# Two gated cross-attention layers on one core: 64-row key blocks and a refitted order

## The chip, the core and the metric

The kernel runs on one core of one Trainium2 chip. Its engines are TensorE (PE, with its weight loads listed apart as PEld), VectorE (DVE), ScalarE (ACT), GpSimd (POOL) and SyncE (SP), and DMA queues that SP, ACT and POOL issue to. The metric is the device time in microseconds (us) of one execution. Three executions of the kernel before took 652.01, 653.55 and 655.19 us; the median is 653.55 us.

## What is computed

Sixteen batch items of 128 tokens by 256 features pass through two layers. Each layer adds a gated cross-attention and a gated feed-forward part to the stream (cut to what matters here):

```python
x = x + tanh(g_xattn[0]) * L0_xattn(layernorm(x), ctx, ctx, Wc, bc)   # 16 heads in 4 groups, head size 16
x = x + tanh(g_ffn[0])   * L0_ffn(layernorm(x), w_gate, w_up, w_down) # silu(gate)*up, best 2 of each 4 kept, down
x = x + tanh(g_xattn[1]) * L1_xattn(layernorm(x), ctx, ctx)           # 32 heads in 8 groups, head size 8
x = x + tanh(g_ffn[1])   * L1_ffn(layernorm(x), ...)                  # 8 experts, best 2, and a shared one
# attention: softmax(q @ k.T * scale) @ v, 4 query heads to each key group
# L1_ffn: scores = sqrt(softplus(x @ gate_w.T)); the two largest of scores + gate_b choose and weigh the experts
```

The keys and values of both layers come from the same context (128 rows of 64 numbers for each item).

## The kernel before

One **unit** is one layer of one item. The 32 units are numbered 0 to 31 in the order in which they run: first layer of items 0 to 3 (units 0 to 3), then second layer of item 0 and first layer of item 4 (units 4 and 5), and so on in such **pairs** up to unit 27, then the second layer of the last four items (units 28 to 31). Each unit has four parts on every engine: attention_1 (norm, queries, score maxima), attention_2 (scores again, softmax, values, for the first layer the projection), ffn_1 and ffn_2. Several units are under way at once. Each engine's program is one list: `merge` cuts the parts into steps at each `yield`, gives each step a number from the table `TIMES` (plus 20000 for each unit) and sorts. So the order of the steps on an engine is fixed by hand-set or fitted numbers, the same for all units of a layer, and an engine that waits for a semaphore holds all that stands behind it in its list. SP has no such table: it goes through the units in a loop, `norm_read`, `keys_read` of the unit before, `maxima`, `result` of three units before, each with its waits.

For exactness the float32 operands are split in a high and a low part (`_hi`, `_lo`), and a product is two or three matmuls into the same bank.

**First layer's attention.** The queries of the 4 groups lie in 32-row blocks: `q0a` holds high part (16 rows) and low part (16 rows), `q0b` holds the high part again (16 rows) and the negated maximum (one row). The keys stand against them in `k0a` (high, high) and `k0b` (low part, and a row of ones). Four PE transposes turn `q0a` (line 751, into QK[0]), four matmuls of 512 columns (line 790) give approximate scores, from which DVE takes each head's maximum (line 1093) into a column of `q0b`. Then four more transposes turn `q0b` with the maxima in it (into PV[0]), ACT copies the result to `qt` (line 652), and each group takes two matmuls of 512 columns, with `k0a` (line 819) and `k0b` (line 820). ACT's exp (line 659) follows.

**Second layer's attention.** With head size 8, high, low, high and the maximum fit into one 32-row block, so one matmul for each group does (line 822). The maxima stand in `mx`, are turned alone (line 806), copied by ACT to `mt` (line 654) and put into rows of `qt` by two DMAs that SP issues in `maxima` (line 385).

**Second layer's gate.** The router's 8 columns stand behind the shared expert's columns in `w13_r`. For each of two 128-row slices PE runs three matmuls: high tokens by 360 columns (line 908), high tokens by the gate's low part `gate_lo`, 8 columns (line 910), low tokens by 360 columns (line 912). ACT reads the sum (lines 690, 691), and a chain of small steps on ACT, POOL and DVE leads to the experts' weights.

**The start.** Items 0 and 1 get their first-layer keys straight from SBUF. For the others the split keys are written to DRAM, `kd0a` and `kd0b` for the first layer (lines 340, 342), `kd1` for the second (line 345), and read back item by item (`load_k0`, lines 306 and 308). All of these, and the load of `w_down` between them (line 343), are issued by SP in `stage_keys`, which then waits for `kd0`'s writes. POOL issues the load of the experts' weights, `load_w13` (line 564), after waiting for `w_up` to arrive. `up_lo` and `down_lo` are made by DVE (lines 1045 and 1054).

## Time and profile before

| | |
|---|---|
| median of three executions | 653.55 us |
| the profiled execution, first to last instruction | 650.6 us |
| PE busy | 583.8 us (90%) |
| DVE busy | 471.9 us (73%) |
| ACT busy | 436.7 us (67%) |
| POOL busy | 238.4 us (37%) |
| PE busy from 0 to 107.3 us | 65.81 of 107.3 us |
| PE busy from 107.3 to 538.4 us | 420.33 of 431.1 us |
| PE busy from 538.4 to 650.6 us | 97.62 of 112.2 us |

The profile lists every instruction of one execution with its start, its length, and, where its engine stood idle before it, the instruction or transfer that ended the idle time ("<-issue" where the profile shows none). Matmuls overlap each other in the engine, so what one costs in a full stream is the distance from its start to the next start, not its own length. 107.3 and 538.4 us are the starts of the maxima's transpose (line 806) of unit 4 and of unit 28: between them lie twelve pairs.

### The profile page before, as it was taken

The page shows a single profiled execution, that of the slowest core. Times are in us where ns is not written, and L with a number is a line of the kernel's source. Part 1 is how long each engine was busy: PE and PEld are TensorE (multiplying, and loading weights), DVE is VectorE, ACT ScalarE, POOL GpSimd, SP SyncE. Part 2 cuts the span into 40 slices and gives each one's busy share as a digit, 9 for nine tenths or more (in the row PEclk, how much of TensorE's full clock was granted, in tenths as well). Part 3 has the DMA queues.
Part 4 walks back from the last instruction along what each step waited for, and adds up shares of the span by engine and source line. Part 5 has one row for each costly group of instructions (what it writes and reads, how often), then busy time and mean ns, then how long its engine had stood idle before and what let it go on. Part 6 is the DMA issues. An engine that isn't in the chain of part 4 may idle for free.

```text
span 650.6 us, 10817 instructions
## 1 busy us (share of the span) xinstructions
PE 583.8 (90%) x3552; PEld 450.4 (69%) x3552; DVE 471.9 (73%) x1152; ACT 436.7 (67%) x812; POOL 238.4 (37%) x498
## 2 busy tenths in 40 slices
PE   2644788999999999999999999999999999999886
PEld 1222566777878777777878787777778786767675
DVE  5351878686969788796869697887969696966444
ACT  3251755677776877676777868776777778678952
POOL 4440435261534334251615343342515152341120
PEclk9965999999999999999999999999999999999999
DMA  5842006000000000000000000000000000000000
GB/s 169 334 152 74 8 17 109 18 10 17 15 22 9 22 14 20 8 18 17 18 19 16 19 9 22 14 19 9 19 8 11 8 11 10 10 8 2 10 8 17
DMA packets 24694, 21.44 MB, mean 33 GB/s; under 512 B 9872, under 2 KB 23680, under 8 KB 23744
## 3 DMA queue, kind: packets, MB, share of 16 engines
q1 hardware_dynamic: 22272, 15.14, 8.1%
q0 software_dynamic: 1888, 4.87, 2.5%
q10 hardware_dynamic: 480, 0.75, 0.5%
q8 instruction: 29, 0.48, 0.3%
q14 instruction: 25, 0.20, 0.1%
HBM read 12.61 MB, written 5.24 MB: 27 GB/s over the span
## 4 chain that ended last, share of the span: by engine, by line
PE 64%; ACT 13%; POOL 8%; DVE 7%; issue 7%; ACTq 0%; DVEq 0%; POOLq 0%
PE bank L743 12%; PE bank L751 12%; PE bank L746 11%; PE bank L790 7%; PE bank L833 7%; PE bank L745 5%; PE bank L822 4%; ACT L659 3%; POOL rt L549 3%; ACT pt L659 2%; ACT L697 2%; PE bank L819 2%; PE bank L820 2%; PE bank L912 1%; POOL a_rs L461 1%
## 5 line engine op out<-in xcount | busy, mean ns | idle before, releaser
L659 ACT ACTIVATE pt<-bank 128x512 f32<-128x512 f32 x192 | 109.3, 602 | 9.0 <-PE bank L822 5.5
L1093 DVE TENSOR_REDUCE mx<-bank 128x4 f32<-128x512 f32 x128 | 86.1, 684 | 8.3 <-PE bank L790 7.5
L708 ACT ACTIVATE ht_hi<-bank 128x512 fp32r<-128x512 f32 (+1 forms) x96 | 50.5, 543 | 61.4 <-PE bank L751 60.7
L743 PE MATMUL bank<-w_r,at_hi 128*128 128x352 f32 x256 | 88.3, 346 | 3.5 <-DVE work L1201 0.9
L458 POOL TENSOR_SCALAR a_ve<-a_mv 128x1 f32<-128x1 f32 x32 | 9.1, 284 | 216.0 <-DVE a_mv L1063 215.1
L746 PE MATMUL bank<-w_r,at_lo 128*128 128x352 f32 x256 | 82.2, 323 | 0.0
L1138 DVE SCALAR_TENSOR_TENSOR work<-bank,cw,work 128x176 f32<-128x176 f32 x128 | 45.3, 396 | 42.4 <-ACT work L725 28.4
L1232 DVE TENSOR_TENSOR ht_lo<-bank,ht_hi 128x512 fp32r<-128x512 f32 (+1 forms) x96 | 58.0, 618 | 18.4 <-ACT ht_hi L708 18.3
L1093 DVE TENSOR_REDUCE q0b<-bank 128x4 f32<-128x512 f32 x64 | 42.6, 688 | 36.6 <-PE bank L790 36.4
L822 PE MATMUL bank<-qt,k 128*128 128x512 f32 x128 | 54.1, 443 | 7.4 <-DMA qt<-mt 3.3
L743 PEld LDWEIGHTS bank<-w_r,at_hi 128*128 128x128 f32 x256 | 48.4, 189 | 15.4 <-DVE work L1201 5.8
L743 PE MATMUL bank<-up_hi,at_hi 128*128 128x512 f32 x128 | 55.5, 433 | 0.0
L751 PE MATMUL bank<-ident,work 128*128 128x128 f32 x336 | 50.5, 275 | 4.5 <-DVE work L1138 2.5
L790 PE MATMUL bank<-k,qt 128*128 128x512 f32 x128 | 49.6, 426 | 2.4 <-ACT qt L643 1.9
L745 PE MATMUL bank<-up_lo,at_hi 128*128 128x512 f32 x128 | 50.9, 397 | 0.0
L746 PE MATMUL bank<-up_hi,at_lo 128*128 128x512 f32 x128 | 50.7, 396 | 0.0
L743 PE MATMUL bank<-w_r,ht_hi 128*128 128x256 f32 x208 | 50.2, 281 | 0.0
L746 PE MATMUL bank<-w_r,ht_lo 128*128 128x256 f32 x208 | 49.9, 279 | 0.0
L833 PE MATMUL bank<-pt,v 128*32 128x512 f32 x384 | 49.6, 619 | 0.0
L746 PEld LDWEIGHTS bank<-w_r,at_lo 128*128 128x128 f32 x256 | 48.2, 188 | 1.9
L751 PEld LDWEIGHTS bank<-ident,work 128*128 128x128 f32 x336 | 40.2, 141 | 13.5 <-DVE work L1138 3.7
L517 POOL TENSOR_TENSOR work<-work,keep 128x512 f32<-128x512 f32 x32 | 37.3, 1166 | 25.0 <-DVE keep L1169 25.0
(163 smaller groups left out, 1540.0 us busy)
## 6 DMA issues: line engine op xcount, KB each, us to landing
w_r<-in_w POOLq DMA_DIRECT2D x1, 3168.0 KB, 11.1
x<-in_x SPq DMA_DIRECT2D x16, 128.0 KB, 2.1
work<-in_w_up SPq DMA_DIRECT2D x2, 1024.0 KB, 6.1
k<-kd SPq DMA_DIRECT2D x128, 12.0 KB
out<-y SPq DMA_DIRECT2D x16, 128.0 KB, 1.7
w_r<-in_w POOLq DMA_DIRECT2D x1, 1536.0 KB, 7.1
kd0a<-down_hi SPq DMA_DIRECT2D x2, 512.0 KB
pt<-in_w_down SPq DMA_DIRECT2D x1, 1024.0 KB, 22.4
```

Of the source, the lines that this page charges most:

```text
L659: act.activation(pt[:, g, :], PV[g % 2][:, :], ACT.Exp, scale=float(HD[L]) ** -0.5)\
L708: act.activation(ht_hi[:, 4 * t:4 * t + cols // P, :], DOWN[b][:, 0:cols].rearrange("p (k t) -> p k t", t=P), ACT.Copy)\
L743: pe.matmul(o, a_hi, w_hi, start=first, stop=False, skip_group_check=free)
L745: pe.matmul(o, a_hi, w_lo, start=False, stop=False, skip_group_check=free)
L746: return pe.matmul(o, a_lo, w_hi, start=False, stop=last, skip_group_check=free)
L751: last = pe.transpose(o[:, P * k:P * (k + 1)], src(k), ident[:, :])
L790: pe.matmul(QK[(1 + m) % 2][:, :], qt[b][:, t, P * j:P * (j + 1)], k_[:, 4 * t:4 * t + 4, :].rearrange("p g t -> p (g t)"), start=True, st ...
L822: last = pe.matmul(o, k1[c][:, g, :], qt[b][:, g // 4, :], start=True, stop=True)
L833: last = pe.matmul(PV[0][BLK * g:BLK * (g + 1), :], vv[:, 4 * t + g, :], pt[:, 4 * t + g, :], start=t == 0, stop=t == tiles - 1, skip_grou ...
L1093: dve.tensor_reduce(o, QK[(1 + m) % 2][:, :].rearrange("p (g t) -> p g t", t=T), AX.X, ALU.max, negate=True).then_inc(S["a_r"], step)
L1138: last = dve.scalar_tensor_tensor(out=hid[b][:, EI * e:EI * (e + 1)], in0=o[:, EI * k:EI * (k + 1)], scalar=cw[b][:, e:e + 1], in1=sg[b][: ...
L1232: dve.tensor_tensor(ht_lo[:, r, :], DOWN[b][:, 0:cols].rearrange("p (k t) -> p k t", t=P), ht_hi[:, r, :].bitcast(F32), ALU.subtract).then ...
```

## The change

- First layer's attention: the blocks are 64 rows, so high, low, high and the maximum (row 48) fit into one block, two groups side by side in 128 rows. `q0`, `k0` and `kd0` replace `q0a`/`q0b`, `k0a`/`k0b`, `kd0a`/`kd0b`. The scores for the maxima take eight matmuls of 256 columns in place of four of 512; the second scores one matmul of 512 columns for each group in place of two; the queries are turned in two times four transposes ahead of the maxima.
- The first layer's maxima now go the way of the second layer's: own tile `mx0`, one transpose (into QK[0] instead of PV[0], and as the last step of attention_1 on PE and ACT, for both layers), ACT's copy to one of two `mt`, two DMAs from SP into `qt`. `maxima` on SP runs for both layers.
- `load_k0` issues four transfers for an item in place of eight.
- Gate: `gate_lo` stands beside `gate_hi` in `w13_r`; one matmul of 368 columns replaces line 908 and line 910. The two halves of the logits are added by a new DVE step (`f_sum`), for which ACT now waits.
- Staging: `kd1`'s three writes and the load of `w_down` move from SP to POOL (`stage_keys_1`, `load_down`); `load_w13` stands later in POOL's list. Some clearing on POOL and one wait at the end of `late_constants` go.
- Order: all of `TIMES` is new, and a table `OWN` gives units 0 to 5 and 27 to 31 numbers of their own.

```diff
-        k0a = [sb(f"k0a_{s}", [P, G0, T], F32R) for s in range(2)]
-        k0b = [sb(f"k0b_{s}", [P, G0, T], F32R) for s in range(2)]
+        k0 = [sb(f"k0_{s}", [P, G0, T], F32R) for s in range(2)]
...
-        mt = sb("mt", [2 * 4 * HPG, P], F32R)
+        mt = [sb(f"mt{b}", [2 * 4 * HPG, P], F32R) for b in range(2)]
...
+                    own = OWN[name].get((n, h))
+                    steps += [(t, n, h, run) for t in own or [SLOT * n + t for t in TIMES[name][h, L]]]
... SP
             def load_k0(i, s):
                 for g in range(G0):
-                    sp.dma_start(k0a[s][BLK * g:BLK * (g + 1), g, :].bitcast(F32),
-                                 kd0a[g].rearrange("a d (b t) -> (a d) b t", t=T)[:, i, :]).then_inc(ld_k0[s], 16)
-                    sp.dma_start(k0b[s][BLK * g:BLK * g + HD0, g, :].bitcast(F32),
-                                 kd0b[g].rearrange("d (b t) -> d b t", t=T)[:, i, :]).then_inc(ld_k0[s], 16)
+                    r = BLK0 * (g % 2)
+                    sp.dma_start(k0[s][r:r + 3 * HD0, g, :].bitcast(F32),
+                                 kd0[g].rearrange("a d (b t) -> (a d) b t", t=T)[:, i, :]).then_inc(ld_k0[s], 16)
...
                 for a in range(2):
-                    sp.dma_start(kd0a[:, a], kh.bitcast(F32)).then_inc(S["scratch_k0"], 16)
+                    sp.dma_start(kd0[:, a], kh.bitcast(F32)).then_inc(S["scratch_k0"], 16)
                 sp.wait_ge(S["c_kl"], 2)
-                sp.dma_start(kd0b.rearrange("g d n -> (g d) n"), kl.bitcast(F32)).then_inc(S["scratch_k0"], 16)
-                sp.dma_start(down_raw, w_down.rearrange("(k p) n -> p k n", p=P)).then_inc(S["ld_down"], 16)
-                for a, part in enumerate((kh, kh, kl)):
-                    sp.dma_start(kd1[:, a], part.bitcast(F32)).then_inc(S["scratch_k1"], 16)
+                sp.dma_start(kd0[:, 2], kl.bitcast(F32)).then_inc(S["scratch_k0"], 16)
                 sp.wait_ge(S["scratch_k0"], 16 * 3)
...
             def maxima(L, i):
-                if L == 1:
-                    wait(sp, "a_mt", at[L, i])
...
+                n = at[L, i]
+                b = n % 2
+                wait(sp, "a_mt", n)
+                for t in range(2):
+                    w = HPG * G[L] // 2
+                    sp.dma_start(qt[b][3 * HD[L]:P:BLK0 if L == 0 else BLK, t, :].bitcast(F32),
+                                 mt[b][w * t:w * (t + 1), :].bitcast(F32)).then_inc(ld_m[b], 16)
... POOL
+            def stage_keys_1():
+                pool.wait_ge(S["c_kh"], 2)
+                pool.wait_ge(S["c_kl"], 2)
+                for a, part in enumerate((kh, kh, kl)):
+                    pool.dma_start(kd1[:, a], part.bitcast(F32)).then_inc(S["scratch_k1"], 16)
+                yield
+
+            def load_down():
+                pool.wait_ge(S["c_kl"], 2)
+                pool.dma_start(down_raw, w_down.rearrange("(k p) n -> p k n", p=P)).then_inc(S["ld_down"], 16)
+                yield
... ACT, end of attention_1
+                wait(act, "a_mt_ps", n)
+                w = HPG * G[L]
+                act.activation(mt[b][0:w, :], QK[0][0:w, 0:P], ACT.Copy).then_inc(S["a_mt"], 1)
... PE, attention_1
+                wait_before(pe, "a_mt", n)
...
-                    pe.matmul(QK[(1 + m) % 2][:, :], qt[b][:, t, P * j:P * (j + 1)],
-                              k_[:, 4 * t:4 * t + 4, :].rearrange("p g t -> p (g t)"), start=True, stop=True)\
-                      .then_inc(S["a_m"], step)
+                    o = QK[(1 + m) % 2]
+                    if L == 0:
+                        for u in range(2):
+                            last = pe.matmul(o[:, 2 * T * u:2 * T * (u + 1)], qt[b][:, u, P * j:P * (j + 1)],
+                                             k_[:, 2 * u:2 * u + 2, :].rearrange("p g t -> p (g t)"),
+                                             start=u == 0, stop=u == 1, skip_group_check=True)
... PE, attention_2
+                pe.wait_ge(ld_m[b], 32 * use(n))
...
-                        pe.matmul(o, k0a[c][:, g, :], qt[b][:, 0, :], start=True, stop=False)
-                        last = pe.matmul(o, k0b[c][:, g, :], qt[b][:, 1, :], start=False, stop=True)
...
+                    pe.matmul(PV[g % 2][:, :], k_[:, g, :], qt[b][:, g // (G[L] // 2), :], start=True, stop=True)\
+                      .then_inc(S["a_s"], step)
... PE, ffn_1 of the second layer
-                        pe.matmul(UP[0][:, 0:PAIR + E], at_hi[b][:, k, :], w13_r[:, k, c0:c0 + PAIR + E],
+                        pe.matmul(UP[0][:, 0:PAIR + 2 * E], at_hi[b][:, k, :], w13_r[:, k, c0:c0 + PAIR + 2 * E],
                                   start=k == 0, stop=False, skip_group_check=True)
-                        pe.matmul(UP[0][:, PAIR:PAIR + E], at_hi[b][:, k, :], gate_lo[:, k, :],
-                                  start=False, stop=False, skip_group_check=True)
... DVE, ffn_1 of the second layer
+                    wait(dve, "f_sh", i)
+                    parts = UP[0][:, PAIR:PAIR + 2 * E].rearrange("p (a e) -> p e a", a=2)
+                    dve.tensor_reduce(rt[:, 10, :], parts, AX.X, ALU.add).then_inc(S["f_sum"], 1)
```

What the new tables make of the lists, where it matters below. From here on `u13` means unit 13. On PE, for a first-layer unit such as u13: its maxima's transpose, then the two hidden transposes of u10 (8 transposes), two steps of u11's gate (6 matmuls of 512 columns), 4 transposes of u10, two steps of u11's up part (6 matmuls of 512), u10's down steps 11-0-1, 2-3 and 4-7 (18 matmuls of 256 columns), then u13's first second-score matmul. On ACT u13's copy to `mt` stands behind u10's copies of the turned hidden values, the first query copy of u14 and u11's abs. For a second-layer unit there are 14 matmuls of 352 columns and a transpose between its maxima's transpose and its first second-score matmul, where there were 12 and a transpose. At the start, DVE has `split_up` (the two subtractions of line 1045) between u0's `ao_lo` and the statistics of u2; POOL has `late_constants`, u1's low query part, `stage_keys_1`, `load_down`, u1's residual and values; `load_w13` follows u2's low query part.

## Rows read from the trace of the kernel before

**Rows 1.** Windows view; columns: stretch, length, busy time (instructions) by engine, clock, DMA.

```profile
107.30:538.40 431.10, 420.33 (x2637) 331.50 (x2635) 340.79 (x847) 315.14 (x595) 171.10 (x355) 1.00 0.05 15
0.00:107.30 107.30, 65.81 (x310) 43.45 (x311) 62.02 (x120) 46.68 (x75) 39.73 (x81) 0.89 0.45 131
538.40:650.60 112.20, 97.62 (x610) 75.45 (x609) 69.07 (x186) 74.88 (x143) 27.57 (x63) 1.00 0.03 9
...
45.40:57.40 12.00, 0.00 (x0) 0.01 (x1) 0.42 (x1) 0.39 (x1) 0.00 (x0) 0.50 0.39 141
62.00:101.50 39.50, 33.30 (x191) 24.76 (x190) 31.88 (x68) 25.12 (x41) 17.44 (x32) 1.00 0.06 14
```

**Rows 2.** Timeline of PE: the maxima's transposes of units 4 and 28.

```profile
107.29 0.27 PE L806 MATMUL bank<-ident,mx 128*32 128x128 f32 x1
...
538.35 0.28 PE L806 MATMUL bank<-ident,mx 128*32 128x128 f32 x1
```

**Rows 3.** Timeline of PE in one pair; columns: start, length, engine, line, operation.

```profile
313.08 0.40 PE L819 MATMUL bank<-qt,k0a 128*128 128x512 f32 x1
313.31 0.40 PE L820 MATMUL bank<-qt,k0b 128*128 128x512 f32 x1
...
316.95 0.17 PE L910 MATMUL bank<-gate_lo,at_hi 128*128 128x8 f32 x1
...
317.22 0.32 PE L908 MATMUL bank<-w_r,at_hi 128*128 128x360 f32 x1
...
322.98 0.28 PE L745 MATMUL bank<-down_lo,ht_hi 128*128 128x256 f32 x1
323.09 0.28 PE L746 MATMUL bank<-down_hi,ht_lo 128*128 128x256 f32 x1
323.25 0.28 PE L806 MATMUL bank<-ident,mx 128*32 128x128 f32 x1
323.29 0.41 PE L743 MATMUL bank<-w_r,at_hi 128*128 128x352 f32 x1
323.53 0.32 PE L746 MATMUL bank<-w_r,at_lo 128*128 128x352 f32 x1
323.69 0.32 PE L743 MATMUL bank<-w_r,at_hi 128*128 128x352 f32 x1
```

**Rows 4.** Timelines of PE, ACT and SP: hidden transposes, abs, and the maxima's hand-over.

```profile
303.94 1.03 PE L751 MATMUL bank<-ident,work 128*128 128x128 f32 x8
305.55 0.64 ACT L684 ACTIVATE work<-work 128x512 f32<-128x512 f32 x1
...
323.57 0.27 ACT L654 ACTIVATE mt<-bank 32x128 fp32r<-32x128 f32 x1
323.86 1.11 SPq L385 DMA_DIRECT2D qt<-mt  x2
326.19 0.73 PE L822 MATMUL bank<-qt,k 128*128 128x512 f32 x2 [0.26 <-DMA qt<-mt]
```

**Rows 5.** Timeline of the first 60 us; in brackets the idle time before and its end.

```profile
8.54 0.76 POOL L473 TENSOR_TENSOR q0a<-a_xn,q0a 128x256 f32<-128x256 f32 x1 [0.28 <-ACT q0a L627]
19.20 0.98 POOL L564 DMA_DIRECT2D w_r<-in_w  x1 [9.90 <-DMA work<-in_w_up]
25.66 17.25 SPq L345 DMA_DIRECT2D kd<-down_hi  x2
35.31 0.42 DVE L1060 BATCH_NORM_STATS2 a_stat<-x 128x6 f32<-128x256 f32 x1
38.00 4.99 DVE L1045 TENSOR_TENSOR up_lo<-work,up_hi 128x2048 fp32r<-128x2048 f32 x2
38.05 2.79 POOL L473 TENSOR_TENSOR q0a<-a_xn,q0a 128x256 f32<-128x256 f32 x1 [1.08 <-ACT q0a L627]
42.11 0.60 ACT L639 ACTIVATE qt<-bank 128x512 fp32r<-128x512 f32 x1 [1.21 <-PE bank L751]
57.42 1.19 PE L790 MATMUL bank<-k0a,qt 128*128 128x512 f32 x2 [12.04 <-issue]
```

**Rows 6.** Lines view of DVE: one of the small steps of the gate's chain.

```profile
L1218 DVE TENSOR_REDUCE rank<-cmp 128x8 f32<-128x128 bf16 x16 | 4.6, 286 | 0.5
```

More of the change, by code:

```diff
@@ L573, in load_w2 @@
                 yield
-            merge("Pool", (attention_1, attention_2, ffn_1, ffn_2), (one_hot_1, late_constants, load_w13, load_w2))
+            merge("Pool", (attention_1, attention_2, ffn_1, ffn_2), (one_hot_1, late_constants, stage_keys_1, load_down, load_w13, load_w2))
         @block.scalar
@@ L688, in ffn_1 @@
                     yield
-                    wait(act, "f_sh", i)
-                    act.activation(rt[:, 0, :], UP[0][:, PAIR:PAIR + E], ACT.Abs)
-                    act.activation(rt[:, 7, :], UP[0][:, PAIR:PAIR + E], ACT.Relu).then_inc(S["f_lg"], 1)
+                    wait(act, "f_sum", i)
+                    act.activation(rt[:, 0, :], rt[:, 10, :], ACT.Abs)
+                    act.activation(rt[:, 7, :], rt[:, 10, :], ACT.Relu).then_inc(S["f_lg"], 1)
                     yield
@@ L785, in attention_1 @@
                         wait(pe, "a_qt", n)
-                        if L == 1:
-                            wait(pe, "a_qt2", i)
+                        wait(pe, "a_qt2", n)
                     if m >= 2:
                         wait_part(pe, "a_r", n, step * (m - 1))
-                    pe.matmul(QK[(1 + m) % 2][:, :], qt[b][:, t, P * j:P * (j + 1)],
-                              k_[:, 4 * t:4 * t + 4, :].rearrange("p g t -> p (g t)"), start=True, stop=True)\
-                      .then_inc(S["a_m"], step)
+                    o = QK[(1 + m) % 2]
[4 more added lines that the diff above has]
+                                             start=u == 0, stop=u == 1, skip_group_check=True)
+                    else:
+                        last = pe.matmul(o[:, :], qt[b][:, t, P * j:P * (j + 1)],
+                                         k_[:, 4 * t:4 * t + 4, :].rearrange("p g t -> p (g t)"), start=True, stop=True)
+                    last.then_inc(S["a_m"], step)
+                yield
+                wait_part(pe, "a_r", n, 8)
+                w = HPG * G[L]
+                mx = mx0[:, :, :, :] if L == 0 else mx1[:, :, :, :]
+                pe.transpose(QK[0][0:w, 0:P], mx.rearrange("p t g j -> p (t g j)"), ident[:, :])\
+                  .then_inc(S["a_mt_ps"], 1)
             def attention_2(i, L):
@@ L888, in ffn_1 @@
                         yield
+                        if c == 0:
+                            wait(pe, "f_at_hi", n)
+                            wait(pe, "f_at_lo", n)
                         for b_, off, name in ((0, 0, "f_g"), (1, I0, "f_u")):
@@ L903, in ffn_1 @@
                     yield
+                    wait(pe, "f_at_hi", n)
+                    wait(pe, "f_at_lo", n)
                     c0 = 2 * E * EI
@@ L918, in ffn_1 @@
                     wait(pe, "f_hs", i)
-                    wait(pe, "f_lg", i)
+                    wait(pe, "f_sum", i)
                     yield from gate_or_up(UP[0], b, 0, 0, "f_g")
```

259 lines of the change are left out of this document (140 added, 119 removed), and 165 rows, old and new, of tables (OWN, TIMES).

## The prediction

> **What bounds the kernel now.** I read the windows view first, split where the work changes character, and then the timeline of one pair. Between unit 4 and unit 28 lie twelve pairs [rows 2]; they take (538.35 - 107.29)/12 = 35.92 us each, and TensorE is busy for 420.33 of those 431.1 us at full clock, while DVE, the next, is busy for 340.79 [rows 1]. So in this stretch TensorE's stream is the bound: an instruction taken out of it shortens the pair by its distance to the next start, and one that is off TensorE costs nothing unless it makes TensorE wait. The start is different: in the first 107.3 us TensorE works for 65.81 us, and one hole alone, 45.4 to 57.4 us, is empty [rows 1]. The end has 112.2 - 97.62 = 14.6 us of holes spread over many short waits [rows 1]. I therefore make three sums, and set them against the profiled 650.6 us; the median, 653.55, lies 2.95 above it, and I carry that difference over.
>
> **The pairs.** Each pair has one first-layer and one second-layer unit.
>
> Removed, first layer: four of the eight second-score matmuls. One costs 313.31 - 313.08 = 0.23 us in the stream [rows 3]: 4 x 0.23 = 0.92.
>
> Split, first layer: eight matmuls of 256 columns for four of 512. Matmuls of 256 columns with a fresh weight load each start 323.09 - 322.98 = 0.11 apart [rows 3], half of 0.23: nothing gained or lost. The eight query transposes were four and four before: nothing.
>
> Added, first layer: one transpose of the maxima. Around the one of the second layer the stream goes 323.09, 323.25, 323.29, 323.53, 323.69 [rows 3]: 0.16 to reach it where 0.11 is usual, 0.04 over it, and 0.24 for the next matmul where 0.16 is usual. Sum 0.05 + 0.04 + 0.08 = 0.17.
>
> Removed, second layer: the 8-column matmul, twice. From its start to the next but one it takes 317.22 - 316.95 = 0.27 with the matmul behind it [rows 3], which alone would take 0.16 (a 352-column one: 323.69 - 323.53). So 0.11 each, 0.22. The eight columns more in its neighbour are 8/352 of 0.16, nothing.
>
> Second-layer hand-over: two more matmuls (2 x 0.16) now cover it, against a wait of 0.26 here [rows 3, 4]: between 0 and 0.3, I take 0.1.
>
> Sum for a pair: -0.92 + 0.17 - 0.22 - 0.1 = -1.07; twelve pairs give -12.8, a new pair of 34.85 us. Bounds: without the 0.1 and with the transpose twice as dear -0.8 (-9.6); with all the wait gone -1.25 (-15).
>
> What has to stay hidden for this is the first layer's new way for the maxima: ACT's copy, SP's two DMAs, the landing. In the second layer it takes from the copy's start at 323.57 to the matmul at 326.19, 2.6 us [rows 4]. In ACT's new list the copy stands behind the hidden copies and u11's abs; here that abs ends at 305.55 + 0.64 = 306.19, 2.25 after the hidden transposes began at 303.94 [rows 4]. So the maxima are in `qt` about 4.9 us behind their transpose. TensorE's list has between the two 12 transposes, 12 matmuls of 512 and 18 of 256 columns: 1.0 for eight [rows 4], half of that for four, 12 x 0.23 and 18 x 0.11 [rows 3], together 6.2 us. Cover 6.2, need 4.9: I cost it at nothing; what it costs beyond 1.3 us of delay is the second rival. On SP two issues more (1.11 us [rows 4]) stand against four key loads fewer; behind the new wait for ACT's copy stand `result` of three units before and the next unit's loads, which are needed a unit later. TensorE's new wait for the copy before the next query transposes stands behind the second scores, which have waited for the DMA already, and DVE's for the transpose behind that: both nothing. ACT's copy (0.27 [rows 4]) and DVE's `f_sum` lie beside TensorE. `f_sum` is new in the gate's chain; the nearest row is a 0.286 us reduction [rows 6], and the chain is covered by twelve matmuls and more. ACT's steps of the chain stand behind its new wait. It counts only in the last unit.
>
> **The start.** Unit 2's first score matmul comes at 57.42 after 12.04 us of idling with no engine named [rows 5]; its queries were ready at 42.11 + 0.60 = 42.71. It waited for keys read back from DRAM, and these loads stood on SP behind the two `kd1` issues that took 17.25 us from 25.66 on [rows 5]. With `kd1` and `w_down` on POOL the keys come much earlier. POOL pays four issues; one took 0.98 [rows 5], so 4 us, before u1's residual and values, which SP's `norm_read` awaits; u1 needs them only at its values. `load_w13`, which kept POOL waiting for 9.90 us [rows 5], is now later.
>
> What is late next? In DVE's new list `split_up`, 4.99 us, stands ahead of u2's statistics. It ended at 42.99 here [rows 5]; I leave it there. From u2's statistics to its ready queries it took 42.71 - 35.31 = 7.4 us [rows 5]. So u2's scores can start at about 50.4 instead of 57.4: -7.0. Bounds: `split_up` four earlier, -11; keys no earlier than now, 0. Four units of lighter attention, 4 x (0.92 - 0.17) = 3, half of it beside waits: -1.5. Against this, unit 0 now pays the maxima's DMA with nothing to cover it, 2.6 less the 0.6 of the copy that it replaces: +2.0, but so far its scores stopped anyway for POOL's 9.90 us wait: I take +0.5. Between 62.0 and 101.5 there are 39.5 - 33.3 = 6.2 us of holes [rows 1], of which numbers fitted to each unit may close some: -2, from 0 to -5. Sum -10, bounds +1 to -17.
>
> [...]
>
> **The end.** Four second-layer units lose 0.22 each and unit 27 0.75: 1.6. The last unit's chain gains about 0.4 through `f_sum`. Reordering of the last units may close some of 14.6 us. I take -2, bounds +1 to -6.
>
> **Sum.** 653.55 - 12.8 - 10 - 2 = 628.75; I say 628.5.
>
> **Rivals.**
> 1. *The start is not shortened.* `kd1`'s and `w_down`'s transfers still move beside `kd0`'s, and u1's maxima now stand on SP behind the key loads of `keys_read`, so that u1 waits where u2 did. For: the hole has half clock and DMA busy for 0.39 [rows 1], so transfers were still under way. POOL's 2.79 and DVE's 4.99 beside each other bound the extra at 5 us and more. Then only 0 to 3 of the 10 come: 636 to 640.
> 2. *The first layer's maxima come late in each pair*; this ends slower. Place: ACT's copy behind u11's abs, which waits for DVE's product, and SP's loop. Price: every us beyond the 1.3 of margin stops TensorE once in each pair, 12 us in all. From (12.8 + 12)/12 + 1.3 = 3.4 us of delay on, all is lost; with 4.5 us the time is 653.55 - 24.8 + 12 x 3.2 = 667. Against: no row of ACT's list here shows such delays in the pairs.
> 3. *The pair has another bound* that TensorE's 97.5% hides, a loop through ACT and DVE of 35.9 us, so that matmuls taken out turn into waits (the change doesn't do what it says). Then 653.55 - 12 = 641.5. Against: DVE is busy for 28.4 of 35.9 [rows 1], and the list is refitted.
> 4. *More than I count*: the unit-wise numbers close most holes at both ends, start -17, end -6: 653.55 - 12.8 - 23 = 617.5.
>
> **How the numbers follow.** Forecast 0.54 (620 to 635), rival 1 0.16, rival 2 0.06, rival 3 0.10, rival 4 0.14. The range 613 to 642 holds the forecast, rivals 1, 3 and most of 4. A measurement of this kernel tells about 0.5% (3.3 us) from no change. Faster: all but rival 2 and an overlap of 1 and 3, 0.91; same: that overlap, 0.03; slower: 0.06.
>
> **What would show it.** Right: the maxima's transposes of second-layer units 34.9 us apart in the middle; no line with low keys in attention_2; no wait of the first layer's second scores for `qt<-mt` worth over 0.3 us; unit 2's scores at about 50 us and no 12 us hole. Wrong: a pair of 35.5 or more, a first-layer wait for `qt<-mt` in every pair (rival 2), or SP issues that still last for 10 us and more around 25 to 45 us (rival 1).

## The result: slower by 1.1%

The changed kernel takes 660.32 us (median of four executions, 659.08 to 662.25), the kernel before, on the same chip, 654.37 (652.01 to 655.66). The ratio is 1.011, 95% interval 1.007 to 1.014. The forecast was 628.5, the range 613 to 642: the time lies outside it, on the other side of no change. The profiled execution has a span of 658.4 us, 7.8 more than the one before. Of `e1_by_group` below, the profiled execution took 651.9 us and the other three 638.63 to 640.84; its time and ratio go by the three, its lines show the longer one.

The first view tells where the time went. It lists the last step of the second layer, DVE's write of `y`, once for all 16 items: count, length, then the start of the first and of the last. The kernel before (first line) gave its first output at 168.0, the changed one at 182.2.

```profile
L1265 DVE SCALAR_TENSOR_TENSOR y<-bank,tg,xr x16: 473/484/485, 168.0 to 648.0; 128x256 f32<-128x256 f32 x16
```

```profile
L1454 DVE SCALAR_TENSOR_TENSOR y<-bank,tg,xr x16: 483/484/486, 182.2 to 655.7; 128x256 f32<-128x256 f32 x16
```

So the start lost 14.2 us where 10 were to be won. From the first output on the changed kernel is quicker: 473.5 us to the last one, where it was 480.0. The windows view, cut at the first and the eleventh output (columns as in [rows 1]), splits this: ten pairs take 356.1 instead of 358.6 us, the end 120.1 instead of 124.0. The kernel before:

```profile
0.00:168.00 168.00, 122.08 (x642) 86.52 (x643) 107.61 (x232) 89.26 (x153) 64.96 (x132) 0.92 0.30 88
168.00:526.60 358.60, 352.31 (x2221) 279.01 (x2220) 283.96 (x710) 263.76 (x501) 139.21 (x291) 1.00 0.06 15
526.60:650.60 124.00, 109.37 (x691) 84.86 (x690) 80.30 (x211) 83.67 (x160) 34.24 (x77) 1.00 0.03 10
```

The changed kernel:

```profile
0.00:182.20 182.20, 119.11 (x649) 91.02 (x649) 105.84 (x234) 88.42 (x158) 65.27 (x132) 0.97 0.29 81
182.20:538.30 356.10, 341.25 (x2212) 275.31 (x2213) 278.05 (x722) 262.76 (x511) 138.93 (x292) 1.00 0.06 15
538.30:658.40 120.10, 107.71 (x677) 84.09 (x675) 80.51 (x214) 85.02 (x161) 34.03 (x76) 1.00 0.03 10
```

In the ten pairs TensorE is busy 352.31 - 341.25 = 11.1 us less, 1.1 for each pair, as the sum of the prediction had it. But the pair is only 0.37 shorter: 35.49 us between two outputs (median of ten) instead of 35.86. Two questions follow: what holds the start, and what took 0.7 us of each pair.

**The start.** SP's timeline of the changed kernel (start, length, line, transfer) shows one hole: SP issued `kd0`'s three writes and then stood in its wait for them until 56.17. Behind that wait stood item 3's rows, item 2's keys and unit 1's maxima.

```profile
22.03 1.15 SPq L528 DMA_DIRECT2D kd<-down_hi  x2
23.23 2.05 SPq L530 DMA_DIRECT2D kd<-down_lo  x1
56.17 0.34 SPq L474 DMA_DIRECT2D x<-in_x  x1
...
57.66 2.46 SPq L496 DMA_DIRECT2D k<-kd  x4
60.16 1.16 SPq L570 DMA_DIRECT2D qt<-mt  x2
```

TensorE's timeline shows who paid: unit 1's maxima were turned at 38.68, and its second scores came 30 us later. Unit 2's first scores follow at 73.25, where they stood at 57.42 [rows 5] and were forecast for 50.4.

```profile
38.68 0.38 PE L988 MATMUL bank<-ident,mx 128*16 128x128 f32 x1 [0.86 <-DVE mx L1278]
68.72 1.19 PE L1005 MATMUL bank<-qt,k 128*128 128x512 f32 x2 [28.05 <-DMA qt<-mt]
73.25 1.20 PE L977 MATMUL bank<-k,qt 128*128 128x256 f32 x4 [0.35 <-ACT qt L833]
```

The list of DMA issues in this stretch (size, median time from issue to landing) shows how slow everything was: a 512 KB write took 28.1 us, and the 3168 KB of w13 19.7, where the kernel before needed 11.1.

```profile
w_r<-in_w POOLq DMA_DIRECT2D x1, 3168.0 KB, 19.7
kd<-down_lo POOLq DMA_DIRECT2D x1, 512.0 KB, 28.1
```

**The pairs.** The list of TensorE's waits from 200 to 520 us (engine and line, what ended the wait; sum, times, longest) has two that the kernel before had not, each once in each of nine pairs:

```profile
PE bank L1005 <- ACT pt L846: 4.8, 9, 0.5
PE bank L930 <- DVE ht_lo L1421: 4.7, 9, 0.5
```

The chain of waits through one pair (start, length, what) leaves TensorE twice. First behind the first score matmul of a first-layer unit, over ACT's table load for exp (line 846), two exps and an abs between them; then for 7 us over ACT and DVE:

```profile
323.15 0.24 PE bank L1005
323.46 0.67 ACT L846
...
324.76 0.60 ACT pt L846
...
326.50 0.47 PE bank L1005
...
333.09 1.28 ACT L884
...
335.32 1.20 DVE mx L1278 x2
...
338.98 0.19 DVE ht_lo L1421
...
339.30 0.40 PE bank L930
```

### The profile page after: what moved, and what is told of

Same layout as the page of the kernel before. It is cut to its first block, busy times and chain, and to the rows that moved or that the text cites. A ratio compares the mean times of both kernels' runs of the same rounds, so it can differ in the third digit from the quotient of the medians.

```text
span 658.4 us, 10821 instructions
## 1 busy us (share of the span) xinstructions
PE 568.1 (86%) x3536; PEld 450.4 (68%) x3536; DVE 464.4 (71%) x1168; ACT 436.2 (66%) x828; POOL 238.2 (36%) x499
## 4 chain that ended last, share of the span: by engine, by line
PE 62%; ACT 11%; DVE 10%; DMA 8%; issue 4%; SPq 4%; POOL 1%; DVEq 0%; ACTq 0%
PE bank L930 13%; PE bank L933 12%; PE bank L938 11%; PE bank L1016 7%; PE bank L1005 6%; DMA kd<-down_lo 5%; PE bank L932 5%; PE bank L981 4%; DMA qt<-mt 3%; ACT L884 2%; PE bank L977 2%; ACT pt L846 2%; DVE mx L1278 2%; ACT ht_hi L895 2%; SPq L488 1%
## 5 line engine op out<-in xcount | busy, mean ns | idle before, releaser
L1278 DVE TENSOR_REDUCE mx<-bank 128x4 f32<-128x512 f32 x192 | 127.3, 685 | 61.7 <-PE bank L977 53.0
L1005 PE MATMUL bank<-qt,k 128*128 128x512 f32 x192 | 78.2, 440 | 48.7 <-DMA qt<-mt 37.6
L1005 PEld LDWEIGHTS bank<-qt,k 128*128 128x128 f32 x192 | 36.7, 198 | 64.0 <-issue 56.6
L1421 DVE TENSOR_TENSOR ht_lo<-bank,ht_hi 128x512 fp32r<-128x512 f32 (+1 forms) x96 | 58.6, 616 | 13.5 <-ACT ht_hi L895 11.9
L654 POOL TENSOR_TENSOR q<-a_xn,q 128x256 f32<-128x256 f32 x32 | 23.8, 744 | 122.1 <-ACT q L824 122.1
L981 PE MATMUL bank<-k,qt 128*128 128x512 f32 x128 | 51.5, 430 | 2.5 <-ACT qt L833 1.6
L930 PE MATMUL bank<-up_hi,at_hi 128*128 128x512 f32 x128 | 53.4, 417 | 0.1
L938 PE MATMUL bank<-ident,q 128*128 128x128 f32 x256 | 38.0, 296 | 13.0 <-ACT q L826 12.6
## 6 DMA issues: line engine op xcount, KB each, us to landing
w_r<-in_w POOLq DMA_DIRECT2D x1, 3168.0 KB, 19.7
```

Source lines behind the costliest of these rows:

```text
L930: pe.matmul(o, a_hi, w_hi, start=first, stop=False, skip_group_check=free)
L938: last = pe.transpose(o[:, P * k:P * (k + 1)], src(k), ident[:, :])
L981: last = pe.matmul(o[:, :], qt[b][:, t, P * j:P * (j + 1)], k_[:, 4 * t:4 * t + 4, :].rearrange("p g t -> p (g t)"), start=True, stop=True)
L1005: pe.matmul(PV[g % 2][:, :], k_[:, g, :], qt[b][:, g // (G[L] // 2), :], start=True, stop=True)\
L1278: dve.tensor_reduce(o, QK[(1 + m) % 2][:, :].rearrange("p (g t) -> p g t", t=T), AX.X, ALU.max, negate=True).then_inc(S["a_r"], step)
L1421: dve.tensor_tensor(ht_lo[:, r, :], DOWN[b][:, 0:cols].rearrange("p (k t) -> p k t", t=P), ht_hi[:, r, :].bitcast(F32), ALU.subtract).then ...
```

## The experiments

All kernels in one table: the median time, the ratio to the kernel before on the same chip with its 95% interval, the start of unit 1's second scores, the start of the first `y`, and the median distance between two outputs in the pairs (the last three from the profiled execution). The two kernels without an interval were run once.

```
kernel                 us      ratio (interval)        unit 1   first y   pair
before                 654.37                            37.5    168.0    35.86
changed                660.32  1.011 (1.007 to 1.014)    68.7    182.2    35.49
e2_maxima_first        657.85  1.009 (1.006 to 1.012)    59.9    179.3    35.46
e9_w13_only            654.29  1.002 (1.000 to 1.004)    62.9    176.4    35.49
e3_staging_on_sp       653.56  1.001 (0.999 to 1.004)    63.1    174.3    35.47
e1_by_group            638.97  0.980 (0.975 to 0.986)    58.5    174.0    35.47
e7_w13_after           641.24  0.983 (0.979 to 0.987)    50.4    165.7    35.47
e6_behind              640.41  0.982 (0.977 to 0.987)    49.5    161.1    35.48
e5_pair                645.62  0.990 (0.984 to 0.995)    68.9    179.7    34.32
e12_table_only         645.31  0.989 (0.986 to 0.992)    68.7    179.5    34.35
e8_all                 626.25  0.960 (0.957 to 0.963)    49.6    160.4    34.34
e10_behind_maxima      625.5   0.958 (0.956 to 0.960)    44.4    159.7    34.32
e15_w2_later           621.05  0.951 (0.948 to 0.954)    44.5    154.5    34.33
e11_matmuls_back       632.61  (one run)                 49.9    163.6    34.78
e13_before_by_group    647.15  0.990 (0.987 to 0.993)    36.7    163.9    35.85
e14_before_plus4       658.84  (one run)                 36.3    169.2    36.36
```

### The start: few engines, a shared path, or the order on SP

Theory A: `kd0`'s writes ran over few of the 16 DMA engines, because the outermost count of their pattern is 4, and all behind them on SP had to wait. Rival B: they shared the engines with `kd1` and `w_down` on POOL's queue. Rival C: the small transfer of the maxima is itself held up by other transfers.

**e1_by_group** cuts each write in four:

```diff
-                    sp.dma_start(kd0[:, a], kh.bitcast(F32)).then_inc(S["scratch_k0"], 16)
+                    for g in range(G0):
+                        sp.dma_start(kd0[g, a], kh[HD0 * g:HD0 * (g + 1)].bitcast(F32)).then_inc(S["scratch_k0"], 16)
```

> The changed kernel with each of kd0's three writes cut into four, one for each group: 16 rows instead of a pattern whose outermost count is 4. In the changed kernel these writes were issued at 22.0 to 25.3 us and SP stood until 56.17 for them; their 8 KB packets took 309 ns each and few of the 16 DMA engines were busy. Theory A (few engines carry the writes, and everything on SP stands behind them): over 16 engines 192 packets are 12 for each engine, 12 x 0.31 = 3.7 us if alone, so with the issues of 12 transfers (0.6 us each, estimated from the two that took 1.15) kd0 has landed by 33 to 38 us; unit 1's maxima DMA is issued at about 40 instead of 60.16, its first second-score matmul starts at 42 to 47 instead of 68.72, unit 2's scores at 50 to 55 instead of 73.25, and the run takes 638 to 646. Rival B (kd1, w_down and the rest of the traffic on POOL's queue fill the DMA engines, however many carry kd0): kd0 still lands after 50 us and the run stays within 3 us of 660.

Measured: 638.97 us, 0.980 of the kernel before where the changed kernel takes 1.011. The trace's packets show the cause. From 24 to 26 us nothing else moved, and `kd0`'s 8 KB packets went at 13 in 2 us in the changed kernel and at 58 here. In the changed kernel they never got faster: from 44 to 48 us, with POOL's queue nearly still, 33 packets moved in 4 us, most of them at 0.31 us each (0.37 in the mean), so by an estimate (33 x 0.37 / 4) some three engines carried them. The time agrees with A; `kd0` did not land by 38 as A had it, but at 45.7. Then unit 1 met a new hold: POOL issued w13 just ahead of the maxima:

```profile
47.79 0.85 POOL L759 DMA_DIRECT2D w_r<-in_w  x1
48.41 1.06 SPq L572 DMA_DIRECT2D qt<-mt  x2
58.45 1.19 PE L1007 MATMUL bank<-qt,k 128*128 128x512 f32 x2 [17.55 <-DMA qt<-mt]
```

**e2_maxima_first** changes only the order on SP (unit 1's maxima ahead of the wait for `kd0`):

```diff
+                if t == 1:
+                    steps = ((0, maxima), (0, norm_read), (1, keys_read))
```

> The changed kernel with one thing moved on SP: unit 1's maxima go out ahead of the wait for kd0 and of item 2's key loads; the writes are as they were. Theory A says that the order on SP holds unit 1, and kd0's landing holds unit 2: the maxima are issued at about 39.3 (their copy ends at 39.3 in the changed kernel), unit 1's first second-score matmul starts at 42 to 48 instead of 68.72, but unit 2's scores still wait for keys that can be read only from 56 us on: 60 to 62 instead of 73.25. The run takes 647 to 652. Rival C (the transfer itself was slow: 8.5 us to land where the pairs need 1.5): it lands behind the queued packets of kd0 and w_down, unit 1 starts after 50, and no more than 5 us come back. Rival B expects what A does here.

Measured: 657.85, so hardly anything came back, and rival C is the one that its trace shows. The maxima were issued 20 us earlier, and landed only some 2 us behind `kd0`:

```profile
39.53 1.87 SPq L571 DMA_DIRECT2D qt<-mt  x2
57.80 2.40 SPq L496 DMA_DIRECT2D k<-kd  x4
59.94 1.19 PE L1009 MATMUL bank<-qt,k 128*128 128x512 f32 x2 [19.13 <-DMA qt<-mt]
```

The order on SP, which rival 1 of the prediction named, was thus not by itself what held unit 1: issued ahead of SP's wait, the maxima still stood behind the transfers that were under way.

**e9_w13_only** and **e7_w13_after** make POOL wait for unit 1's maxima before it issues w13, the first in the changed kernel, the second in e1_by_group:

```diff
             def load_w13():
+                pool.wait_ge(ld_m[1], 32)
```

> The changed kernel with only the wait of e7_w13_after: load_w13 after unit 1's maxima have landed; kd0's writes as they were, on few engines. In the changed kernel w13 came at 47.56, while kd0's packets were still moving, and the maxima issued at 60.16 took 8.5 us to land. If w13 holds the small transfer: it lands 1.5 to 3 us behind its issue, and kd0 lands up to 4 us earlier, so unit 1's second scores start at 58 to 63 instead of 68.72 and the run takes 649 to 655 (changed kernel: 659 by the ratio to the kernel before). If kd0's own packets on the few engines are all that counts, the landing stays at 6 us and more and the run above 656.

> e1_by_group with one wait more: POOL issues load_w13 only when unit 1's maxima have landed. In e1_by_group the maxima were issued at 48.41, w13 at 47.79; w13's 12.7 KB packets filled all engines from 49 to 57.5, the maxima's sixteen 512-byte packets moved at 55 to 57.5, and unit 1's scores started at 58.45. If the small transfer stood behind the large one, it now lands within 3 us: scores at 50 to 52, the run takes 631 to 635. If it was slow for another reason (a transfer from 8 partitions into scattered rows), the scores stay at 56 or later and the run at 637 or more.

Measured in e9: SP left its wait at 57.84, no earlier than with w13 beside it (that part of the expectation missed), but the maxima, issued at 60.56, were there at 62.93 (2.4 us instead of 8.5), and the run took 654.29, as expected. In e7 the same:

```profile
48.14 1.05 SPq L572 DMA_DIRECT2D qt<-mt  x2
50.41 1.19 PE L1008 MATMUL bank<-qt,k 128*128 128x512 f32 x2 [9.71 <-DMA qt<-mt]
```

So two transfers of 4 KB that take 2.3 us alone took 8.5 (changed kernel) and 10 us (e1_by_group) beside 3 MB. The run of e7, 641.24, is above the 631 to 635 expected, and no better than e1_by_group's 638.97, although its profiled first output, 165.7, comes earlier than the 174.0 there. What the wait for w13 is worth in e1_by_group is thus not shown; in the changed kernel (e9) it is worth the step from 1.011 to 1.002.

**e3_staging_on_sp** puts `kd1` and `w_down` back on SP behind `kd0`; **e6_behind** leaves them on POOL, but behind `kd0`'s landing (with e1_by_group's edit):

```diff
             def stage_keys_1():
+                pool.wait_ge(S["scratch_k0"], 16 * 3 * G0)
```

> The changed kernel with kd1's three writes and the load of w_down back on SP behind kd0's writes, as in the kernel before; POOL keeps load_w13 where it is. If the move to POOL's queue is what costs the start (rival B: two queues share the DMA engines and kd0 gets half), kd0 lands by about 42 as in the kernel before, SP is through its issues by about 43, the maxima go out at 44 to 46, unit 1's second scores start at 47 to 50 and the run takes 642 to 650. If kd0's own pattern is the cause (theory A), the three writes still take long, and the issues of kd1 now stand ahead of the maxima too: unit 1's second scores not before 55, and the run takes 652 to 662.

> The changed kernel with kd0 written group by group (as in e1_by_group) and POOL's staging, kd1 and w_down, moved behind it: POOL waits for kd0's writes first, and the four issues stand behind unit 1's residual and values. In e1_by_group kd0 was still under way until 45.7 us although its packets came from all engines, because kd1's and w_down's packets (from 26.4 us on) moved between them. If that sharing is the rest of kd0's delay, kd0 lands by 33, the maxima go out right behind their copy at 39 to 40, and unit 1's second scores start at 41 to 47, depending on how long the maxima stand behind kd1's and w_down's packets, against 58.45 in e1_by_group; the run takes 624 to 631 (e1_by_group: 639.9). If the sharing were harmless, kd0 would land no earlier than 42 and the run stay at 637 or more.

Measured in e3: `kd0` had landed by 43, as B expected, against 56 in the changed kernel, so sharing with POOL's queue is a part of it; but the maxima left only at 51.83, then met w13, and 653.56 lies in A's range. In e6 `kd0` landed by 31.4 and the maxima left at 39.35, both as expected; unit 1 still started only at 49.52, because `kd1` and `w_down` now moved in front of the maxima, and the run stayed at 640.41 where 624 to 631 was expected:

```profile
39.35 4.04 SPq L572 DMA_DIRECT2D qt<-mt  x2
49.52 1.19 PE L1008 MATMUL bank<-qt,k 128*128 128x512 f32 x2 [8.88 <-DMA qt<-mt]
```

**e13_before_by_group** makes the edit of e1_by_group in the kernel before, whose `kd0a` has an outermost count of 4 as well:

> The kernel before with one edit: the two writes of kd0a, whose outermost count is 4, cut into four each, one for each group. The prediction put the empty 12 us before unit 2's first scores (57.42) down to the 17.25 us in which SP issued kd1. If these issues were slow because SP's queue was still draining kd0a over few engines, the issues now end by 34 to 38 instead of 42.9, unit 2's scores start at 49 to 53, and the run gains 3 to 7 us (645 to 649). If kd1's own issues were slow, nothing changes: 57 and 651 to 653.

Measured: 647.15, and unit 2's scores at 49.97 instead of 57.42. SP's issue of `kd1`, 17.25 us in [rows 5], takes 4.74:

```profile
29.95 4.74 SPq L346 DMA_DIRECT2D kd<-down_hi  x2
49.97 1.19 PE L791 MATMUL bank<-k0a,qt 128*128 128x512 f32 x2 [5.71 <-issue]
```

The 12 us hole on which the prediction built its start thus had the same cause in part, and a cut of two transfers takes it from 12.04 to 5.71 us without the change. A second cause shows in the landings. Cut into eight, `kd0a`'s writes of 128 KB took 7.7 us (median from issue to landing) in this kernel, and the same writes 3.0 us in e10_behind_maxima below. Here w13, issued at 19.23, was moving when they were issued (22.31 on): its last piece ended at 29.55, and the first of their 8 KB pieces moved at 29.29. So in the kernel before, too, SP's writes stood behind POOL's large load.

### The pairs: two waits or one loop

**e5_pair** brings the table load forward by an exp of one column ahead of the wait, and moves the last slice of the hidden values one step earlier on three engines; **e12_table_only** has the first edit alone:

```diff
+                    if L == 0 and g == 0:
+                        act.wait_ge(S["c_mem"], 6)
+                        act.activation(warm[:, :], neg_half[:, :], ACT.Exp)
                     wait_part(act, "a_s", n, step * (g + 1))
```

> The changed kernel with the start untouched and two edits for the pairs (units 6 to 26). One: an exp of one column on ACT, whose result is not used, ahead of the first-layer softmax's first wait, so that the 1.28 us table load lies in ACT's idle 2.42 us and not behind the first score matmul. Two: the last slice of the hidden values is turned one matmul step earlier, and its two halves are made earlier on ACT and DVE. The changed kernel has two stalls of TensorE in each pair, 0.54 us at the second scores (ended by ACT's exp) and 0.53 us at the second pair of experts (ended by DVE's ht_lo), and a pair of 35.46. Theory D (the removed work is really gone, and the new order spends it on these two waits): the pair falls by 0.9 to 1.1 to about 34.5, and the run by 10 to 13 us to 647 to 650. Rival E (a loop through ACT and DVE holds the pair, so closed waits open elsewhere): the pair stays at 35.2 or more and the run at 656 or more.

> The changed kernel with only the first of e5_pair's two edits, the exp of one column that brings ACT's table load forward. e5_pair brought the pair from 35.46 to 34.32. If each of the two waits of 0.54 was its own loss, this gives half: a pair of 34.85 to 34.95, 6 to 7 us less than the changed kernel in all, 652 to 653. If the two are one chain (a late exp delays the steps behind it on ACT and so the hidden values), it gives nearly all, 34.3 to 34.5, or, if the other wait then only grows, nearly nothing, 35.3 or more.

Measured: a pair of 34.32 with both edits, 34.35 with the one, and 645.62 and 645.31 us. So the two waits don't add, and theory D falls in that form: the table load alone costs 35.49 - 34.35 = 1.14 us of each pair. In e12 the other wait is still there and has even grown, without costing anything:

```profile
PE bank L934 <- DVE ht_lo L1425: 5.5, 9, 0.7
PE bank L942 <- DVE f_xn L1254: 2.9, 9, 0.3
```

The timelines show where the 1.14 us lay. In the changed kernel ACT loads its table only when the first second score is there, and TensorE's last one waits for the exp behind it. From the eight transposes of the queries to the turning of `f_xn` TensorE takes 328.27 - 324.39 = 3.88 us:

```profile
323.46 1.28 ACT L846 ACT_TABLE_LOAD   x1 [2.42 <-PE bank L1005]
324.39 1.03 PE L938 MATMUL bank<-ident,q 128*128 128x128 f32 x8
326.50 0.47 PE L1005 MATMUL bank<-qt,k 128*128 128x512 f32 x1 [0.54 <-ACT pt L846]
328.27 0.41 PE L938 MATMUL bank<-ident,f_xn 128*128 128x128 f32 x2
```

In e12 the table is there before the score, and the same work takes 320.32 - 317.41 = 2.91 us:

```profile
314.13 1.28 ACT L848 ACT_TABLE_LOAD   x1
317.41 1.04 PE L942 MATMUL bank<-ident,q 128*128 128x128 f32 x8
320.32 0.41 PE L942 MATMUL bank<-ident,f_xn 128*128 128x128 f32 x2 [0.34 <-DVE f_xn L1254]
```

That is 0.97 of the 1.14 us, at one place, of which the list of waits named only 0.54. What sets this stretch now is DVE's `f_xn`. That one loop through ACT, DVE and TensorE sets the whole pair, as the chain of waits suggests, isn't shown.

**e11_matmuls_back** and **e14_before_plus4** put four matmuls of 512 columns into each first-layer unit, the first in e8_all (all repairs, below), the second in the kernel before:

```diff
+                        pe.matmul(o, k0a[c][:, g, :], qt[b][:, 0, :], start=True, stop=True)
                         pe.matmul(o, k0a[c][:, g, :], qt[b][:, 0, :], start=True, stop=False)
```

> e8_all with the four second-score matmuls that the change took out of each first-layer unit put back as a repeat (each score is computed twice, the second time anew; the output is the same). The prediction costed the four at 0.92 us of each pair. If TensorE's stream is what bounds the pair of e8_all (34.33), the pair becomes 35.25 (35.1 to 35.35) and the run some 11 us longer than e8_all's. If the pair is held elsewhere, the four lie in a wait and the pair stays under 34.8.

> The kernel before with four matmuls of 512 columns more in each first-layer unit: each second score with k0a is computed once more and started anew (the output is the same). e11_matmuls_back did this to the repaired changed kernel, and its pair grew by only 0.45 of 0.92. The prediction took the pair of the kernel before (35.86 between two outputs) to be TensorE's stream. If so, the pair now grows by the whole 4 x 0.23 = 0.92, to 36.7 or more, and the run by about 11 us. If a loop through ACT, POOL and DVE held that pair as well, some of the four lie in its 0.6 us of waits, and the pair stays at 36.5 or less.

Measured: each of them does move its neighbour by 0.23 (e14):

```profile
311.85 0.40 PE L819 MATMUL bank<-qt,k0a 128*128 128x512 f32 x1
312.09 0.39 PE L820 MATMUL bank<-qt,k0a 128*128 128x512 f32 x1
312.32 0.39 PE L821 MATMUL bank<-qt,k0b 128*128 128x512 f32 x1
```

But four of them, 0.92 us, lengthen the pair by 34.78 - 34.34 = 0.44 in e11 and by 36.36 - 35.86 = 0.50 in e14. Both expectations by TensorE's stream (35.25, 36.7) missed. Where the other half went shows in e8_all and e11. From the eight query transposes to the turning of `f_xn` both take 2.89 us (298.29 to 301.18 and 302.75 to 305.64), although two of the four lie between. These two fell into the wait for DVE; the other two cost their full 0.46:

```profile
301.18 0.41 PE L946 MATMUL bank<-ident,f_xn 128*128 128x128 f32 x2 [0.32 <-DVE f_xn L1258]
```

The kernel before has the same: in e14 the last second score starts 2.54 us behind an output where it was 1.84, but `f_xn`'s turning 3.23 where it was 2.90. So about half of what goes into the stream at that place lies in waits.

### The repairs together

**e8_all** has the edits of e1_by_group, e6_behind, e7_w13_after and e5_pair; **e10_behind_maxima** lets `kd1` and `w_down` wait for unit 1's maxima and w13 for unit 2's; **e15_w2_later** moves besides the load of w2 in POOL's list (84549 to 99300).

> All repairs in one: kd0 group by group, kd1 and w_down behind it, w13 behind unit 1's maxima, and the two edits of e5_pair. If the losses are separate and add: unit 1's second scores at 41 to 45, 24 to 27 us earlier than in the changed kernel, of which the start keeps 20 to 25; a pair of 34.3 as in e5_pair, 13 less in all. 659 - 13 - 20 to 25 gives 621 to 626, and if later holes of the start close as well, down to 612. If the start is held by something behind unit 1 (unit 2's keys, the split of w_up on DVE, w13 too late for the second layer), less than 15 come from it and the run takes 631 or more.

> As e8_all, but POOL's loads wait for the small transfers and not the other way round: kd1 and w_down go out when unit 1's maxima have landed, w13 when unit 2's have. In e6_behind and e8_all the maxima were issued at 39.35 and 40.55 and unit 1's second scores started at 49.5 and 49.6, while kd1's and w_down's packets moved. If these still cost the start 7 us, unit 1's scores now start at 41 to 43 and the run takes 617 to 621 (e8_all: 626.25). If the loads only move to where they hold the next small transfers (unit 2's keys or maxima, item 4's rows), less than 3 us come back: 623 or more.

> e10_behind_maxima with the load of w2 (1.5 MB, POOL's queue) a few steps later in POOL's list, about 104 us instead of 96.9. In e10_behind_maxima unit 4's maxima were issued at 98.04, while w2's packets moved until about 104, and TensorE then waited 4.63 us for them (105.11); the changed kernel has the same wait of 4.13 at 126.46. If it is once more a small transfer behind a large one, the wait falls under 1 us, the first output of the second layer comes 2 to 4.6 us earlier than 159.7, and the run takes 621 to 623.5 (e10_behind_maxima: 625.5). If unit 4 is held by something else, the wait stays above 3 us, or another takes its place and the run stays above 624.5.

Measured: e8_all 626.25, at the edge of what adding the losses gives. e10 brings unit 1 5 us further forward and gains less than 1 us, not the 5 to 9 that its expectation gave for that case: unit 1 isn't what is late any more. The next hold in its trace is the same thing a third time, unit 4's maxima beside w2; the changed kernel has it too, with 4.13 us:

```profile
96.88 1.25 POOL L768 DMA_DIRECT2D w_r<-in_w  x1
98.04 1.15 SPq L573 DMA_DIRECT2D qt<-mt  x2
105.11 0.77 PE L1013 MATMUL bank<-qt,k 128*128 128x512 f32 x1 [4.63 <-DMA qt<-mt]
```

In e15 w2 is issued at 104.21, and the wait is gone:

```profile
100.86 0.50 PE L1013 MATMUL bank<-qt,k 128*128 128x512 f32 x1 [0.20 <-DVE xr L1316]
```

The first output comes at 154.5 instead of 159.7, and the run takes 621.05 us, 0.951 of the kernel before. That is 5.2 us for a wait of 4.63. The rest agrees with TensorE's clock: in e10 the granted clock is 0.5 (the lower of its two levels) from 104.0 to 110.8: it fell when TensorE had stood idle since 100.5, and stayed low for 5.7 us behind the wait. In e15 it is 1.00 there.

## Why the prediction was wrong, step by step

- **The start, -10 forecast, +14.2 measured: wrong.** The step that failed is "with `kd1` and `w_down` on POOL the keys come much earlier". It took SP's 17.25 us [rows 5] for the cost of issuing `kd1`. They hung on `kd0a`'s writes, which went over few engines and stood behind w13: with only the cut of `kd0a` the same issues take 4.74 us (e13). The change gave `kd0` three such writes instead of two and set POOL's transfers beside them, and SP stood until 56.17. Rival 1 had both parts of the place (transfers side by side, u1's maxima behind SP's key loads), but only as a gain that fails; it was priced at 0 to 3 us of the 10, not at 24 lost. It bounded the extra by "5 us and more" from compute rows; the hole of 12 us, from which a bound could have been read, was put down to the issue. With the repairs the first output comes 168.0 - 160.4 = 7.6 (e8) to 13.5 us (e15) earlier, and unit 2's scores start at 51.41 in e10, where 50.4 was forecast, so the gain that the step described was there to be had.
- **"Unit 0 now pays the maxima's DMA": sign and size about right, the place too narrow.** Unit 0's second scores waited 4.38 us for it and 0.41 further on, where 0.69 and 3.95 stood before: the old stop at POOL's wait is gone. Yet unit 1's maxima are turned at 38.68, where it was 35.44, and no run shows why. What the sum lacked is the same DMA for units 1 and 4, beside w13 and w2: 8.5 us to land, and a wait of 4.13.
- **The wait for `load_w13` ("is now later").** True, and no gain in all: in the kernel before its 3 MB moved in the first 31 us and held `kd0a`'s writes; the new list sets it at 47.56, where unit 1's maxima are needed.
- **The maxima's hand-over in the pairs, costed at nothing: right.** From the transpose at 316.62 to the first second-score matmul at 322.99 lie 6.4 us (cover reckoned 6.2), and there is no wait for `qt<-mt` there; in the nine pairs from 200 to 520 us one such wait of 0.8 stands. Rival 2 did not come.
- **What the pair's stream loses: about right.** 1.1 us of TensorE's busy time for each pair, against 0.97 (1.07 with the 0.1 of a wait).
- **That the stream is the pair: wrong.** "In this stretch TensorE's stream is the bound", from 97.5% busy, and with it that an instruction taken out shortens the pair by its distance to the next start, is the step that failed. The 512-column matmuls are worth about half of their 0.92 (e11, e14), because part of them lies where TensorE waits anyway (for DVE in e8_all). The pair gained 0.37, because the new order also let TensorE wait for ACT's table load, 1.0 us at one place. Rival 3 is the nearest, matmuls taken out that turn into waits for ACT and DVE; its size was mis-set at no gain at all, and its one loop of 35.9 us isn't shown. With the table load ahead of the scores the pair is 34.35, 0.5 below the 34.85 forecast, but not by the way that the sum took: the table load's 1.14 isn't in it.
- **The end, -2: right in sign, larger.** 124.0 us before, 120.1 after: -3.9.
- **POOL's issues beside VectorE's long subtraction.** Rival 1 took its bound from POOL's and VectorE's work beside each other. No run here shows such a hold on a DMA. In the changed kernel POOL issued at 26 to 29, before the subtraction. In e10 three of its four issues lie beside it (41.78 to 43.75; the subtraction runs from 38.84 to 43.32): they took 1.42 and 0.56 us, and 1.42 and 0.55 without it, and the first packet moved 1.4 us behind the issue, 1.6 without it. The Trainium skill (SBUF — State Buffer, section Who interferes with whom) states that a VectorE operation on two tensors in SBUF contends with GpSimd's reads, and that it was not seen to stall a DMA. The trace agrees with both: POOL's own subtraction took 2.79 us beside it instead of 0.76 [rows 5], the issues nothing more.
- **Sum.** +14.2 - 2.5 - 3.9 = +7.8, the difference of the spans. The sum was cut at the transposes of units 4 and 28; cut at the outputs, 1.7 pairs fall to the start and 0.3 to the end, and its parts read -11.8, -10.7 and -2.4. With the repairs of e8_all: -7.6 to the first output, -14.5 to the eleventh, -4.5 to the end, together -26.6, against a forecast of -25. That the totals are so near is luck: the start gives less, and the pairs give more only by the table load. What failed were two things taken for granted, that POOL's queue costs the keys nothing and that each matmul taken out counts in full.

The Trainium skill (DMA: Bandwidth & Descriptors, section Why a DMA increments its semaphore by 16 and not by 1) states how many engines a transfer gets: the largest number up to 16 that divides the outermost counts of both sides. For 4 groups that is 4, for 16 rows 16; e1_by_group agrees, with 58 packets in 2 us instead of 13. The prediction did not put this rule to `kd0`'s pattern.

## What to carry to other kernels

Before a small transfer is put into a chain that TensorE waits for, list every large transfer that will be under way then, by its landing and not by its issue, and give the order between them by a wait: here that order was worth more than the work taken out. Look at the outermost count of each scratch write. And an engine that is busy for 98% may still not be the bound everywhere: put a known amount of work in, see how much of it comes out as time, and lay the two timelines side by side to find the place that takes the rest.

## What the runs showed of the chip

A transfer on one queue can stand still while another queue's large pieces move. In e1_by_group w13's 12.7 KB pieces (506 ns each) moved from 49 to 57.5 us, and the maxima's sixteen packets of 512 bytes, issued at 48.41, moved only from 55 to 57.5. In e13 `kd0a`'s writes, issued from 22.31 on, moved from 29.29, as w13's pieces came to an end. The Trainium skill (DMA: Bandwidth & Descriptors, section Queues, rings and completion order) states that an engine takes turns between queues by whole packets of some 9 to 17 pieces; w13 has 256 pieces, 16 for each engine, 16 x 0.506 = 8.1 us as an estimate, which is near the 8.5 and 10 us seen. No view here shows where one turn ends.

An exp behind other functions costs a table load of 1.28 us on ACT. Its price is not its length but where it lies: between TensorE's second scores it cost 1.1 us of each pair (e12), as against the same load ahead of them; what is left of its price there, no run shows.

Left open: how much of `kd0`'s delay in the changed kernel is the few engines and how much the sharing, since the two were not taken apart beyond e1, e3 and e6 (landing at 56 in the changed kernel, 45.7 and 43 with one of the two mended, 31.4 with both); what of the refitted order, apart from the three loads and the table load, gains or loses; and the gate's part of the pair, which was not run alone.
